# Combine weights through memory as whole rows, a GpSimd cast behind the layer norm, and identity transposes at the start

### Which function is being tuned?

```python
def attn(x):                                   # x: 1 x 1024 x 256, 16 heads of 128
    q, k, v = rmsnorm(x @ Wq), rmsnorm(x @ Wk), x @ Wv
    scores = q @ k.T / sqrt(128) - slope[h] * distance      # causal
    y = rmsnorm(softmax(scores) @ v)
    return y @ Wproj

def ffn(x):                                    # 8 experts of 176 hidden columns, and a shared one
    scores = sqrt(softplus(x @ gate_w.T))
    idx = top_k(scores + gate_b, 2)
    cw = scores where e in idx, else 0         # tokens x 8: the combine weights
    h[e] = cw[:, e] * silu(x @ w1[e].T) * (x @ w3[e].T)
    return sum_e h[e] @ w2[e].T + (silu(x @ sw1.T) * (x @ sw3.T)) @ sw2.T

x = x + 0.5 * ffn(layernorm(x))
x = x + attn(layernorm(x))
x = x + 0.5 * ffn(layernorm(x))
```

### What does the change do?

- The combine weights are stored in memory as 8 experts by 1024 tokens, by four DMAs instead of one. A tile's DMA then reads one run of 512 weights for each partition, where it read four runs of 128.
- GpSimd's cast of the second up weight waits until the four groups of the layer norm are normalised.
- GpSimd's four steps of the distances come after units 5, 8, 11 and 14 instead of 8, 10, 12 and 14, and its split of a head's weight after unit 18 instead of 20. The doubled `hi` and `lo` steps move from units 14, 16, 18 to 20, 22, 24.
- TensorE transposes the identity into bank 0 of PSUM: 34 times before the first group of data, 6, 8 and 4 times at three later places. Nobody reads these results.

```diff
@@ -109,7 +109,7 @@
         down = kT[:, :, :, :].rearrange("p a b t -> p (a b t)")[:, 0:JT * C].rearrange("p (t c) -> p t c", t=JT)
         hT_tail = sb("hT_tail", [P, 2, BANK], F32R)
         cw_rows = sb("cw_rows", [P, 2, P])
-        cw_spread = nc.dram_tensor("cw_spread", (P, 2 * P), F32).ap()
+        cw_spread = nc.dram_tensor("cw_spread", (E, T), F32).ap()
 
 
         gt, eq = (ysq[:, k * TB * E * E:(k + 1) * TB * E * E].rearrange("p (b f) -> p b f", f=E) for k in range(2))
@@ -371,17 +371,18 @@
 
 
                 sp.wait_ge(s_cwT, f + 1)
-                sp.dma_start(cw_spread, cwT).then_inc(s_cwd, 16)
-                sp.wait_ge(s_cwd, 16 * (f + 1))
-                rows = cw_spread.rearrange("(q e) (n t) -> e n q t", q=4, n=2)
+                columns = cw_spread.rearrange("e (n q t) -> q e n t", n=2, q=4)
+                for q in range(4):
+                    src = cwT[32 * q:32 * q + E, :].rearrange("e (n t) -> e n t", n=2)
+                    sp.dma_start(columns[q], src).then_inc(s_cwd, 16)
+                sp.wait_ge(s_cwd, 64 * (f + 1))
                 for half in range(2):
                     for jt in range(SHARED):
                         parts_ = expert_parts(jt)
                         need(sp, s_cw[jt], 16 * len(parts_) * (2 * f + half))
                         for p0, p1, e in parts_:
-                            src = rows[e, half, :, :].unsqueeze(0).to_broadcast([p1 - p0, 4, P])
-                            dst = cwS[SHARED * half + jt][p0:p1, :].rearrange("p (q t) -> p q t", q=4)
-                            sp.dma_start(dst.bitcast(F32), src).then_inc(s_cw[jt], 16)
+                            src = cw_spread[e, half_columns(half)].unsqueeze(0).to_broadcast([p1 - p0, HT])
+                            sp.dma_start(cwS[SHARED * half + jt][p0:p1, :].bitcast(F32), src).then_inc(s_cw[jt], 16)
 
             for k in range(HB):
                 sp.dma_start(x[:, 2 * k:2 * k + 2, :], x_in[2 * P * k:2 * P * (k + 1), :]
@@ -449,6 +450,7 @@
                 pool.wait_ge(s_in_dsh, 48 * (f + 1))
                 pool.tensor_copy(down[:, SHARED:JT, :], stage_d[:, SHARED:JT, :]).then_inc(s_cast_d, 1)
                 if f == 0:
+                    pool.wait_ge(s_xn, HB)
                     pool.wait_ge(s_in_b, 16)
                     for c in range(CC):
                         pool.tensor_copy(up_b[:, c, 0:JR], stage_b[:, c, 0:JR]).then_inc(s_cast_b, 1)
@@ -503,9 +505,9 @@
             cast_down(0)
             for u in range(4, UNITS):
                 weigh(0, u)
-                if u in (8, 10, 12, 14):
-                    distances((u - 8) // 2)
-                if u == 20:
+                if u in (5, 8, 11, 14):
+                    distances((u - 5) // 3)
+                if u == 18:
                     split_w(0, 0)
             step_t = slope_step[:, :]
 
@@ -624,7 +626,7 @@
                 silu(f, 8)
                 done = 4
                 for u in range(9, UNITS):
-                    for _ in range(2 if u in (14, 16, 18) else 1):
+                    for _ in range(2 if u in (20, 22, 24) else 1):
                         hi(f, done)
                         done += 1
                     silu(f, u)
@@ -1373,12 +1375,21 @@
                     if b % 2:
                         last.then_inc(s_down, 1)
 
+            def keep_busy(count):
+
+                for _ in range(count):
+                    pe.transpose(ps[:, 0, 0:P], ident[:, :], ident[:, :])
+
             def ffn(f):
                 if f == 0:
+                    keep_busy(34)
                     transpose_stream(0)
+                    keep_busy(6)
                     transpose_stream(1)
+                    keep_busy(8)
                     transpose_stream(2)
                     logits(0, 0)
+                    keep_busy(4)
                     transpose_stream(3)
                     up_first(0, 0)
                     logits(0, 1)
```

### Where does the old version spend its time?

One profiled execution on the slowest core, in us unless ns is written; L12 is line 12 of the kernel. 1 busy time (PEld: TensorE's weight loads), 2 busy tenths in 40 slices (PEclk: granted clock), 3 DMA queues, 4 the chain that ended last, 5 costly groups with the idle time before them and its releaser, 6 DMA issues.

```text
span 723.4 us, 12900 instructions
## 1 busy us (share of the span) xinstructions
PE 663.0 (92%) x4054; PEld 601.8 (83%) x4054; DVE 513.3 (71%) x1201; ACT 444.8 (61%) x1011; POOL 306.8 (42%) x196
## 2 busy tenths in 40 slices
PE   4979887799999999999999999999999996787986
PEld 3668676689999999999999999999999985666775
DVE  7735584567796877978778687787877889673545
ACT  4523444487686876868768687686876864242332
POOL 4026842544545444454444544445445412003453
PEclk9999999999999999999999999999999999899999
DMA  6234440000000000000000000000000001004553
GB/s 196 66 72 101 97 75 1 24 22 8 23 9 30 23 7 22 7 29 22 7 22 7 29 22 7 22 7 29 0 7 0 14 1 43 1 18 90 94 86 100
DMA packets 36111, 26.02 MB, mean 36 GB/s; under 512 B 3376, under 2 KB 33520, under 8 KB 36080
## 3 DMA queue, kind: packets, MB, share of 16 engines
q1 hardware_dynamic: 35120, 25.40, 14.6%
q10 hardware_dynamic: 960, 0.22, 0.2%
HBM read 24.31 MB, written 1.31 MB: 35 GB/s over the span
## 4 chain that ended last, share of the span: by engine, by line
PE 66%; SPq 16%; DVE 6%; ACT 4%; DMA 4%; issue 2%; POOL 2%; POOLq 0%; DVEq 0%; ACTq 0%
PE ps L1450 17%; SPq L384 16%; PE ps L1484 14%; PE ps L1430 13%; PE ps L1462 8%; PE ps L1526 6%; PE ps L1501 4%; DMA v_hi<-cw_spread 3%; PE ps L1318 2%; DVE xT_lo L899 1%; ACT srow L677 1%; PE ps L1302 1%; PE ps L1291 1%; DVE srow L892 1%; DMA x<-x_in 1%
## 5 line engine op out<-in xcount | busy, mean ns | idle before, releaser
L1082 DVE CUSTOM_DVE_ANT_0 srow<-ps,alibi 128x128 f32<-128x128 f32 (+7 forms) x128 | 96.5, 754 | 54.6 <-issue 54.4
L689 ACT ACTIVATE pT_hi<-ps 128x512 fp32r<-128x512 f32 (+1 forms) x192 | 90.9, 490 | 63.0 <-PE ps L1462 62.5
L495 POOL TENSOR_TENSOR sq<-qkv 128x1024 f32<-128x1024 f32 x32 | 60.6, 1894 | 127.3 <-ACT qkv L684 127.3
L1090 DVE TENSOR_TENSOR pT_lo<-ps,pT_hi 128x512 fp32r<-128x512 f32 (+1 forms) x192 | 105.9, 552 | 8.2 <-ACT pT_hi L689 4.7
L1430 PE MATMUL ps<-kT,qT_hi 128*128 128x512 f32 (+5 forms) x384 | 100.7, 344 | 3.1 <-DVE qT_lo L1103 2.1
L1450 PE MATMUL ps<-w_hi,xT_hi 128*128 128x384 f32 x256 | 93.6, 366 | 5.1 <-ACT qkv L684 3.3
L677 ACT ACTIVATE srow<-srow,neg_max 128x128 f32<-128x128 f32 (+7 forms) x128 | 98.1, 769 | 0.0
L501 POOL TENSOR_TENSOR qkv<-qkv,qk_r 128x1024 f32<-128x1024 f32 x32 | 60.7, 1898 | 78.2 <-ACT qk_r L710 78.2
L684 ACT ACTIVATE qkv<-ps 128x384 f32<-128x384 f32 x128 | 61.8, 487 | 49.1 <-PE ps L1450 48.2
L1462 PE MATMUL ps<-ident,srow 128*128 128x128 f32 x576 | 89.8, 273 | 2.5 <-DVE pT_lo L1090 1.4
L1450 PE MATMUL ps<-w_lo,xT_hi 128*128 128x384 f32 x256 | 86.6, 338 | 0.0
(11 more groups left out here) (161 smaller groups left out, 1654.8 us busy)
## 6 DMA issues: line engine op xcount, KB each, us to landing
raw<-w_qkv SPq DMA_DIRECT2D x16, 384.0 KB, 2.9
raw<-w_proj SPq DMA_DIRECT2D x16, 128.0 KB, 2.0
pT_hi<-cw_spread SPq DMA_DIRECT2D x6, 256.0 KB, 12.4
pT_lo<-cw_spread SPq DMA_DIRECT2D x6, 256.0 KB, 11.5
raw<-w_down SPq DMA_DIRECT2D x2, 704.0 KB, 6.7
x<-x_in SPq DMA_DIRECT2D x4, 256.0 KB, 4.1
v_hi<-cw_spread SPq DMA_DIRECT2D x4, 256.0 KB, 11.3
out<-x SPq DMA_DIRECT2D x4, 256.0 KB, 4.5
```

Source lines behind the costliest of these rows:

```text
L495: pool.tensor_tensor(sq[:, :, :], qk, qk, ALU.mult).then_inc(s_sq, 1)
L689: act.activation(chunk_part(pT_hi, t, c), chunk_bank(t, c, nb), ACT.Copy).then_inc(s_pthi, 1)
L1082: dve.tensor_tensor_reduce(out=srow[:, P * ROW_AT[t]:P * ROW_AT[t] + k], in0=scores[:, score_at(t):score_at(t) + k], in1=alibi[:, par, T - ...
L1090: dve.tensor_tensor(chunk_part(pT_lo, t, c), chunk_bank(t, c, nb), chunk_part(pT_hi, t, c).bitcast(F32), ALU.subtract).then_inc(s_ptlo, 1)
```

### How long did it take before?

| what | before |
|---|---|
| time, median of 3 runs | 724.66 us (723.97 to 726.83) |
| the profiled execution: its own time, its span | 725.09 us, 723.4 us |
| busy: PE, DVE, ACT, POOL | 663.0, 513.3, 444.8, 306.8 us |
| mean granted TensorE clock | 0.984 |
| chain that ended last | PE 66%, SPq (SyncE's DMA issues) 16%, DVE 6%, ACT 4%, DMA 4% |
| line L384 of SPq in that chain | 16% |
| DMA queue q1 | 35,120 packets, 25.40 MB |

### Did it help?

Run time went down by 3.2%.

The changed kernel takes 701.21 us (median of 4 runs, 700.38 to 702.46) beside 724.32 us for the kernel before: a ratio of 0.9677, 95% interval 0.9648 to 0.9706. The forecast was 698 us, between 689 and 708. The profiled execution took 701.69 us, its span is 700.0 us.

A forecast was written before the change was run, and what follows sets the result against it. The prediction took TensorE, starved while tiles of combine weights spread by DMA, as the bound: 11.5 us in each feed-forward stage, 23 in all, plus 3 at the start, made 26 us saved; 698 us expected, 8 in 10 between 689 and 708.

The forecast's parts named there:

- TensorE is starved by the tiles, and without that a stage takes about 11.5 us less: Both feed-forward stages: TensorE needs about 50 us instead of 60, starts some 3 us earlier, less 1.5 to 2 us stalls.
- Whole rows make a quarter of the packets, and that shortens the spread: Combine-weight tiles by DMA: 2 KB rows replace 512 B pieces, so the spread shrinks from some 68 us to 20 to 25.
- Moving the distances and the doubled steps only fits the new pace: GpSimd's distances and the extra casts in the feed-forward stages: moving them only fits the new pace; no gain of its own claimed.
- The strongest way to the other side: bytes limit the spread at 100 GB/s: Rival, tile spread: bytes limit, not packets; length stays, store, cast and transposes lose 2 us net: 727 us; no separate chance.
- The store in four costs 1.3 us: Store of the combine weights before the spread: four parts instead of one (1.7 us) cost about 1.3 us once.
- The start gains 3 us, 2 from the cast and 1 from the transposes: Kernel start: normalisations clear of GpSimd's cast save 2 us; warm transposes save 1 us, though delaying first data 0.5 to 1.

### Why the time was right and the mechanism was not

**The main cause.** The kernel before kept its combine weights in memory so that the four runs of 512 B that each partition reads lay exactly 32,768 B apart. Each such read spreads the weights of an expert over up to 128 partitions as a tile, which GpSimd needs for one unit. The reads went at 77 to 110 GB/s with the DMA engines about half busy, and a tile of 256 KB landed 11.3 to 12.4 us after its issue, so that GpSimd, and behind it TensorE, waited for tiles. Two variants of the changed kernel, with the weights read as four runs of 512 B again, differ only in this distance: with 32,768 B the kernel took 726.1 us, with 33,280 B 696.8 us; the kernel before took 721.5 us on the same chip. That the four runs fall on the same part of the memory and are served one after another is a likely reason; the runs show the distance and its price, not the part of the memory. The Trainium skill ("DMA: Bandwidth & Descriptors", section "Latency and other measured facts") has such a loss for row pitches at large powers of two, 103 GB/s at 4 MiB against 214 GB/s once padded by 4 KiB, and calls channel aliasing an inference. This case agrees in kind, at a much smaller distance, 32 KiB, and between the runs that one partition reads: 96 GB/s against some 240.

**TensorE is starved by the tiles, and without that a stage takes about 11.5 us less.** The forecast added up 60 us of work shrunk to 50, a start some 3 us earlier, and 1.5 to 2 us left for stalls. This is right in kind, with both terms off in size. The first weighted down product came 11.5 to 11.8 us after the copy of the combine weights, where it took 13.3 to 13.6: 1.8 us earlier, not 3. From it to the residual addition of the second half of the tokens, TensorE took 50.3 us in the second stage (645.66 to 695.91 us), just the 50 us of the forecast and no stall, where the kernel before took 62.5 (656.84 to 719.33): 12.2 us less. With the earlier start that is the 14.0 us saved.

In the first stage the same stretch took 54.4 us (44.12 to 98.51 us), where the kernel before took 60.9 (47.81 to 108.72): 6.5 us less, and 8.3 us saved in all. The 4.1 us more than in the second stage have two parts. Some 1.5 us are the clock: between 46 and 48 us the granted clock is 0.50, which is 1.2 GHz, and the 512-column matmuls start 0.43 us apart instead of 0.23; TensorE had stood idle for 2.4 us just before the stretch. With the new rows alone no such dip is in the trace (granted clock 1.00 from 45 to 60 us) and the stage took 66.1 us from the copy instead of 67.8, so this part belongs to one execution. The other 2.6 us lie at the end: TensorE runs without a gap to 93.5 us, then waits 1.5 us for VectorE's layer norm in front of the attention, and does eight transposes for the attention between the last down products, which the second stage has not:

```profile
94.98 0.66 PE L1293 MATMUL ps<-ident,srow 128*128 128x128 f32 x4 [1.52 <-DVE srow L894]
```

**Whole rows make a quarter of the packets, and that shortens the spread.** This is the step that failed. All packets together fell from 36,111 to 19,119, and the spread of the tiles shrank as forecast, from 66.5 us in the first stage (first read issued at 36.34 us, last tile landed at 102.86) to about 24.5 (36.95 to some 61.5 us, where the DMA rate falls off). But the one did not cause the other: with runs of 512 B kept 640 B apart, 36,015 packets in all, the kernel took 699.7 us. Whole rows helped because a whole row has no distance of 32,768 B in it. That the forecast time was met is luck in this step: the edit that was meant to cut the packets also moved the data. By the forecast mechanism the two variants above, with equal packets, would have taken the same time; they differ by 29.3 us.

**Moving the distances and the doubled steps only fits the new pace.** Right: with the new rows alone the kernel took 702.2 us, with the whole change 701.2.

**The strongest way to the other side: bytes limit the spread at 100 GB/s.** The rival to the forecast was that the spread keeps its length whatever the packets. It named the right doubt, that packets were not the limit, but not the right one of its answers: the same bytes to the same readers went at 240 GB/s once the distance was another.

**The store in four costs 1.3 us.** Mis-sized: in the first stage it took 4.2 us from first issue to first read instead of 1.7, 2.5 us more, and 2.3 us more in the second. Each issue took 0.67 us. In the variant whose stores put the two runs of each partition at adjacent places, four store issues took 1.34 us in all instead of 2.99.

**The start gains 3 us, 2 from the cast and 1 from the transposes.** Mis-sized. The copy of the combine weights came 1.9 us earlier (34.22 to 32.37 us), but with the new rows alone, neither cast nor transposes changed, it came at 31.70 us. In that trace the second group of tokens was taken up at 4.75 us instead of 5.19, and the pair of normalisations ran from 11.71 us, at its 0.87 us with no wait added, and was all but over when GpSimd's cast began at 12.45. As far as two traces of the same start can show, the 2.91 us beside the cast were a matter of when the data came in one execution. The transposes held the first data up by 2.0 us (8.71 instead of 6.70 us), not 0.5 to 1, and without them the kernel took 701.9 us, the same. With everything of the change but the new rows it took 725.96 us beside 723.65: no gain.

So 14.0 and 8.3 us in the stages and 1.9 us at the start, less 0.8 us in the heads, give the 23.4 us, where 26 were forecast.

### What carries over to other kernels?

When small runs are read slowly while the DMA engines are only half busy, look at the distance between the runs before their length: 512 B of padding on a distance of 32,768 B was worth 29.3 us, at least as much as the whole rewrite. Fewer packets and another layout came here in one edit; a run that keeps the short packets and changes only the distance tells them apart. And a collision of two engines in one trace of the start is worth its length only if it is there in the next trace too.

### What did the runs show of the hardware?

- Reads of 512 B runs by up to 128 partitions from four places exactly 32,768 B apart: 77 to 114 GB/s while the tiles were spread, 256 KB tiles landing in 11 to 13 us. From places 33,280 or 640 B apart: 222 to 254 GB/s at full flow, 4.7 to 5.8 us. With one run of 2 KB in place of four: 236 to 268 GB/s, 4.5 to 7.9 us. At these rates packets of 512 B made the issues of a stage some 3 us longer than packets of 2 KB (22.4 against 19.1 us) and the kernel no slower.
- The slow distance does not show as busy DMA engines: in two variants that differ in it alone, their mean share between 45 and 55 us was 0.42 with 32,768 B and 1.21 with 33,280 B. It shows in SyncE's issues, 23.7 us for fifteen instead of 8.0.
- Thirty-four transposes of the identity from 2.12 us on kept TensorE at work for 6.76 us; after them four 128-column transposes took 0.60 us instead of 1.08, and the 512-column matmuls of the logits 0.39 to 0.47 us instead of 0.63 to 0.77. The granted clock of the profile stands at 1.00 in both traces, from 8 and from 6 us on, so this slow pace at the start does not show in it.
